# Graph kernel on one core: the second part of the edge attributes in PSUM, and the third part made one tile earlier

## The chip, the core and the metric

One Trainium2 chip, one of its cores. The metric is the device time of one execution in microseconds (us). The kernel before has a median of 4978.46 us over three runs (4968.23 to 4983.56).

## The reference, cut to what matters

There are 12500 nodes with 16 features and 400000 edges, sorted by `dst`. Each edge has two numbers (`edge_attr_2`) and 16 attributes (`edge_attr_16`).

```python
dx = max(edge_attr_2[:, 0], 1e-6);  inv_dx = 1 / dx
slope_e = edge_attr_2[:, 1] * inv_dx
diff = (x[dst] - x[src]) * inv_dx[:, None]
d1 = segment_sum(diff, dst) - segment_sum(diff, src)
S = segment_sum(slope_e, dst)                     # the same for all 16 features
u = x - clip(dt, 0.01, 2) * (x * d1 + g * S)
x = layernorm(x + u)
x = layernorm(x + segment_sum(edge_attr_16, dst) / max(count(dst), 1))
```

## The kernel before, in words

The edges are cut into 125 chunks of 3200 (128 partitions times 25, `J = 25`). Work runs in stages of one chunk, two stages to a pass of a loop. A stage has 25 tiles of 128 edges on TensorE.

For each tile, VectorE writes a one-hot row block of the source node's high bits (`hi_hot`, L1080, a ring of 13 tiles), and TensorE multiplies it with the "spread" payload of the tile (8 matmuls, L687 and L692) into `ps_src`, which is the sum by `src` and stays in PSUM for the whole kernel. In the same stage, between those matmuls, TensorE does two other things: from tile 6 on it fetches the `dst` rows of the chunk after the next (`take_row`, L624, into the banks of `ps_x`), and from tile 11 on it sums the payload of the next chunk by `dst` (`take_sum`, L641, into `ps_w`); the last of those sums falls in tile 19. Ahead of tile 11 it waits for `parts_ready`, which says that the next chunk's payload is split into its three bf16 parts (`parts_mem`).

VectorE prepares the next chunk while it makes the one-hots of this one. The order of its pieces is a table written out by hand, `PIECES`: after the one-hot of tile j it runs the pieces listed for j. A stage of VectorE begins with `add_window` (L1030), which adds the finished `dst` sums of the chunk to the running total and waits for `win_sum_ready`, which TensorE sends with its last `take_sum`. The pieces that matter here:

- `attr_left` (tile 6, L1016): attributes minus their first bf16 part, which ScalarE has made (L547). The result is `attr_rest`. ScalarE turns it into the second bf16 part (L549).
- `attr_parts` (tile 10, L935): `attr_rest` minus the second part, the third bf16 part.
- `pay` (tile 7, L956): the scaled difference, in PSUM; ScalarE makes its first part (L531).
- `scale` (tile 9, L959 to L967): the largest value of an edge, cut to a power of two; a reduce and four small steps, each of which waits for the one before by the semaphore `dve_step`.
- `scaled` (tile 10, L970): the payload times that power, into bank 1 of `ps_x`; ScalarE makes `halves` from it (L535).
- `left` and `parts` (tiles 11 and 12, L973, L977, L982): the other two parts of the payload; L982 sends `parts_ready`.

GpSimd only gathers: 25 indirect DMAs a chunk fetch the rows of the source nodes (L456). Ahead of every fifth it waits until TensorE has finished with enough tiles (`hi_hot_free`), so that the gather runs a bounded distance ahead. SyncE loads the other inputs; it refills the attributes once `attr_left` is done, and the source indices once VectorE has read them.

Bank 1 of `ps_x` holds rows of `take_row` until VectorE has added them up at tile 2; then it is free until `scaled` is written, and TensorE writes rows there again only after `parts_ready` (`BANK_AT`, tile 11).

Of the kernel before, what the change touches and what calls it, by code (L numbers as in the profile page):

```python
# [5 lines left out]
def gnn_kernel(nc, x, src, dst, edge_attr_16, edge_attr_2, dt_in, g_in, out):  # L6
    f32, bf16, f16, i32 = mybir.dt.float32, mybir.dt.bfloat16, mybir.dt.float16, mybir.dt.int32
    ALU = mybir.AluOpType
# [5 lines left out]
    P = 128  # L14
    NODES, F = x.shape
    EDGES = src.shape[0]
    J = 25
# [44 lines left out]
    with ctx:  # L62
        def sb(name, shape, dt):
            return ctx.enter_context(nc.sbuf_tensor(name, shape, dt))
# [4 lines left out]
        def sem(name):  # L69
            return ctx.enter_context(nc.semaphore(name))  # L70
# [5 lines left out]
        a16 = sb("a16", [P, 2, J * F], f32)  # L76
# [11 lines left out]
        dst_rel = sb("dst_rel", [P, 2, J], f32)  # L88
# [8 lines left out]
        dx = sb("dx", [P, J], f32)  # L97
        w = sb("w", [P, J], f32)
        x_dst_more = sb("x_dst_more", [P, J, F], f32)
        attr_rest = sb("attr_rest", [P, J, F], f32)  # L100
        slope = sb("slope", [P, J], f32)
        PARTW = SPL * V
        parts_mem = sb("parts_mem", [P, J * PARTW + P - PARTW], bf16)
        parts = parts_mem[:, 0:J * PARTW].rearrange("p (j k v) -> p j k v", k=SPL, v=V)
# [5 lines left out]
        scale = sb("scale", [P, 2, J], f32)  # L110
# [45 lines left out]
        scaled = ps_x[:, 1, 0:J * F].rearrange("p (j f) -> p j f", f=F)  # L156
        left = ps_x[:, 2, 0:J * (F + 1)].rearrange("p (j v) -> p j v", v=F + 1)
# [52 lines left out]
        attr1_ready = sem("attr1_ready")  # L210
# [64 lines left out]

        HALF = LO // 2

        turned_src = ps_src[:, :, :].rearrange("p q (h m) -> p (q h) m", m=P)

        def fin_bank(h, half):  # L280
# [16 lines left out]
        def stats(q, i=None):  # L297
# [19 lines left out]
        EARLY = 3  # L317
        LATE_AT = {2: 1, 3: 1, 8: 2}
        PIECES = {2: ["x_of_dst"], 3: ["x_in", "rel2"], 4: ["dst_hot"], 5: ["diff"], 6: ["attr_left", "dst_hot"], 7: ["pay", "lo"],
                  8: ["dst_hot"], 9: ["scale", "dst_hot"], 10: ["scaled", "attr_parts"], 11: ["left", "dst_hot"], 12: ["parts"], 14: ["dst_rel"],  # L320
                  15: ["spread"], 16: ["spread"], 18: ["spread"], 19: ["spread"], 22: ["spread"], 23: ["spread"], 24: ["slope"]}
        FIRST_PIECES = {0: ["dst_rel", "slope"]}
        SECOND_PIECES = {0: ["attr_left", "rel2"] + ["dst_hot"] * 5 + ["attr_parts", "dst_rel", "x_of_dst", "x_in", "lo", "diff", "pay", "scale", "scaled", "left", "parts",
                            "slope"] + ["spread"] * 6}
        FIRST_HALF = ["dst_rel", "slope"]
        A_STEPS, B_STEPS, W_STEPS = 2, 21, 3
        NSTEP = A_STEPS + B_STEPS + W_STEPS

        HOTS_FREE, HOTS_READY = 5, 2
# [149 lines left out]
        def _(act):  # L479
# [42 lines left out]
            def finish(n, k, b, first=False):  # L522

                further_rows(n)
                if not first:
                    attr_parts(n, k, b)
                if isinstance(n, int) and n == 0:
                    act.wait_ge(lo_ready, 1)
                    nc.scalar.copy(lo_rows[:, :, :, :], bc(lo_hot[:, :, :], 3, F)).then_inc(lo_rows_ready, 1)
                act.wait_ge(pay_ready, n + 1)  # L530
                nc.scalar.copy(parts[:, :, 0, 0:F + 1], pay[:, :, :]).then_inc(part0_ready, 1)  # L531
                act.wait_ge(scaled_ready, n + 1)
                if not (isinstance(n, int) and n == 0):
                    act.wait_ge(spread_ready, n * FIVES)
                nc.scalar.copy(halves[:, :, 0, :], scaled[:, :, :]).then_inc(half0_ready, 1)  # L535
                act.wait_ge(left_ready, n + 1)
                nc.scalar.copy(parts[:, :, 1, 0:F + 1], left[:, :, :]).then_inc(part1_ready, 1)  # L537
                if not (isinstance(n, int) and n == 0):
                    act.wait_ge(lo_ready, n + 1)
                    nc.scalar.copy(lo_rows[:, :, :, :], bc(lo_hot[:, :, :], 3, F)).then_inc(lo_rows_ready, 1)  # L540

            def attr_parts(m, k, b, first=False):

                act.wait_ge(a16_loaded[b], k * 32 + 32)
                if not first:
                    act.wait_ge(window_done, m)
                nc.scalar.copy(parts[:, :, 0, F + 1:2 * F + 1], a16[:, b, :].rearrange("p (j f) -> p j f", f=F)).then_inc(attr0_ready, 1)  # L547
                act.wait_ge(attr_left_ready, m + 1)
                nc.scalar.copy(parts[:, :, 1, F + 1:2 * F + 1], attr_rest[:, :, :]).then_inc(attr1_ready, 1)  # L549

            def node_hot(m, b):

# [228 lines left out]
        def _(dve):  # L781
            v = nc.vector
            count = [0]

            def step(ins):
                count[0] += 1
                ins.then_inc(dve_step, 1)
# [111 lines left out]
            def finish(n, k, b, piece, base_step):  # L899
# [32 lines left out]
                if piece == "attr_parts":  # L932
                    dve.wait_ge(attr_left_ready, n + 1)
                    dve.wait_ge(attr1_ready, n + 1)
                    v.tensor_tensor(parts[:, :, 2, F + 1:2 * F + 1], attr_rest[:, :, :], parts[:, :, 1, F + 1:2 * F + 1], ALU.subtract)  # L935
                if piece == "lo":
                    if isinstance(n, int) and n == 0:
                        dve.wait_ge(src_loaded[0], 32)
# [71 lines left out]
                if piece == "attr_left":  # L1010
                    attr_left(n, b)

            def attr_left(m, b):

                dve.wait_ge(attr0_ready, m + 1)
                v.tensor_tensor(attr_rest[:, :, :], a16[:, b, :].rearrange("p (j f) -> p j f", f=F),  # L1016
                                parts[:, :, 0, F + 1:2 * F + 1], ALU.subtract).then_inc(attr_left_ready, 1)

            def add_window(n, b, base_step):
# [219 lines left out]
```

## Time and profile before

| | before |
|---|---|
| median of three runs | 4978.46 us |
| the profiled execution's own time | 4984.18 us |
| its span, first to last instruction | 4982.3 us |
| mean granted TensorE clock | 0.979 |
| TensorE busy with matmuls | 4512.5 us, 91% |
| VectorE busy | 3860.1 us, 77% |
| GpSimd busy | 3298.0 us, 66% |
| ScalarE busy | 1432.5 us, 29% |

The profiled execution took 1.9 us more than its span, and lies 5.7 us over the median of the runs. A view of groups gives, for each source line, how often it ran, its total and mean time, and how long its engine stood idle just before it and what ended that idle time. A view of waits gives the same idle time sorted by who was waited for; there "issue" means that nothing the profile shows ended it, and "remote" that the semaphore came, but from no instruction that had just ended. The timeline gives single instructions.

### The profile page before, as it was taken

Reading aid. Unit: us, or ns where it says so; the run is one execution under the profiler, and the core shown is the slowest. Engines: PE = TensorE matmul, PEld = TensorE weight load, DVE = VectorE, ACT = ScalarE, POOL = GpSimd, SP = SyncE. Lnnn points to the kernel's source line nnn. Section 1 sums busy time; section 2 is a strip of 40 time slices with the busy share of each in tenths; the row PEclk is TensorE's granted clock in tenths of the full one; section 3 lists DMA queues with packets and bytes.
Section 4 is the critical chain, followed back from the end, with each engine's and each line's share of the span. In section 5 each row is a group of like instructions: output and inputs, shape, how many; then the busy total and the mean of one; then the engine's idle time right before and its main releaser. Section 6 shows DMA issues by size and latency. Waiting matters only on the chain. (4 is left out here: it accounts for less than half of the span.)

```text
span 4982.3 us, 76767 instructions
## 1 busy us (share of the span) xinstructions
PE 4512.5 (91%) x31389; PEld 1048.4 (21%) x12640; DVE 3860.1 (77%) x9123; ACT 1432.5 (29%) x1018; POOL 3298.0 (66%) x3133
## 2 busy tenths in 40 slices
PE   3799999999999999999999999999999999999997
PEld 1122222222222222222222222222222222222222
DVE  5687878777777787777777777778787777777787
ACT  3222323232222322223222323223222323233220
POOL 5666666766676666666676666666666667766660
PEclk9999999999999999999999999999999999999998
DMA  3111111111111111111111111111111111111110
GB/s 75 32 32 32 38 33 32 32 38 31 33 32 32 32 39 32 32 32 38 33 32 32 32 39 32 32 32 38 33 32 32 38 33 32 31 32 39 32 29 7
DMA packets 282291, 167.84 MB, mean 34 GB/s; under 512 B 180650, under 2 KB 265774, under 8 KB 282024
## 3 DMA queue, kind: packets, MB, share of 16 engines
q1 hardware_dynamic: 181798, 139.83, 9.5%
q0 software_dynamic: 100000, 25.80, 5.8%
q10 hardware_dynamic: 476, 2.01, 0.1%
q8 instruction: 7, 0.11, 0.0%
q14 instruction: 10, 0.08, 0.0%
HBM read 164.55 MB, written 2.81 MB: 34 GB/s over the span
## 5 line engine op out<-in xcount | busy, mean ns | idle before, releaser
L456 POOL DMA_INDIRECT x_src<-in_x_dram,src_i x3125 | 3291.5, 1053 | 1557.0 <-issue 866.9
L692 PE MATMUL ps_src<-hi_hot,spread_lo 128*128 128x392 bf16 (+1 forms) x18750 | 4195.7, 331 | 79.2 <-issue 76.4
L1080 DVE TENSOR_SCALAR hi_hot<-col_h,hi_f,scale 128x1564 bf16<-128x1564 f16 x3125 | 2155.9, 709 | 174.0 <-remote 76.4
L687 PE MATMUL ps_src<-hi_hot,spread_lo 128*128 128x392 bf16 x6250 | 2071.5, 331 | 236.3 <-issue 113.4
L687 PEld LDWEIGHTS ps_src<-hi_hot,spread_lo 128*128 128x128 f16 x6250 | 620.8, 99 | 2119.4 <-issue 1887.9
L557 ACT ACTIVATE nodes_mem<-rel_all,row_neg 128x3200 bf16<-128x3200 f16 x125 | 370.3, 2962 | 1936.0 <-remote 1552.7
L1059 DVE TENSOR_TENSOR spread_lo<-spread_lo,halves 128x640 f16<-128x640 f16 x1250 | 602.2, 490 | 71.0 <-PE ps_src L692 51.5
L624 PE MATMUL ps_x<-xwin,nodes_mem 112*128 112x48 bf16 x3125 | 581.3, 189 | 71.4 <-DVE parts_mem L982 49.5
L1030 DVE TENSOR_TENSOR dst_sum<-dst_sum,ps_w 102x64 f32 x125 | 27.8, 222 | 719.6 <-remote 629.7
L641 PEld LDWEIGHTS ps_w<-dst_hots,parts_mem 128*128 128x128 bf16 x3125 | 304.6, 98 | 1028.6 <-issue 964.5
L641 PE MATMUL ps_w<-dst_hots,parts_mem 128*128 128x64 bf16 x3125 | 439.6, 194 | 21.3 <-issue 21.2
L624 PEld LDWEIGHTS ps_x<-xwin,nodes_mem 112*128 112x128 bf16 x3125 | 303.4, 98 | 714.0 <-issue 650.1
L559 ACT ACTIVATE nodes_mem<-nodes_mem,ones 128x3200 bf16<-128x3200 bf16 x125 | 370.3, 2962 | 4.1
L540 ACT COPY spread_lo<-lo_hot 128x3200 f16<-128x3200 f16 x124 | 353.8, 2853 | 0.0
L535 ACT CAST halves<-ps_x 128x400 f16<-128x400 f32 x125 | 61.5, 492 | 680.9 <-DVE ps_x L970 395.9
L549 ACT CAST parts_mem<-attr_rest 128x400 bf16<-128x400 f32 x125 | 71.5, 572 | 587.4 <-issue 312.2
L883 DVE TENSOR_REDUCE ps_w<-ps_x 128x160 f32<-128x480 f32 x375 | 191.5, 568 | 34.3 <-remote 34.3
L996 DVE TENSOR_TENSOR dst_hots<-col_h,dst_rel 128x320 bf16<-128x320 f16 x625 | 195.6, 313 | 0.1
L537 ACT CAST parts_mem<-ps_x 128x425 bf16<-128x425 f32 x125 | 68.2, 546 | 126.9 <-DVE ps_x L973 68.6
L531 ACT CAST parts_mem<-ps_w 128x425 bf16<-128x425 f32 x125 | 68.3, 546 | 93.6 <-issue 52.0
L982 DVE TENSOR_TENSOR parts_mem<-ps_x,parts_mem 128x425 bf16<-128x425 f32 x125 | 75.4, 603 | 5.2 <-issue 0.9
L973 DVE TENSOR_TENSOR ps_x<-ps_w,parts_mem 128x425 f32<-128x425 f32 x125 | 74.7, 597 | 0.0
(139 smaller groups left out, 1244.4 us busy)
## 6 DMA issues: line engine op xcount, KB each, us to landing
rel_all<-rel_d SPq DMA_DIRECT2D x125, 800.0 KB
x_src<-in_x_dram,src_i POOLq DMA_INDIRECT x3125
a<-in_edge_attr_dram SPq DMA_DIRECT2D x125, 104.0 KB
a<-in_edge_attr_dram SPq DMA_DIRECT2D x125, 96.0 KB
src_i<-in_src_dram SPq DMA_DIRECT2D x125, 6.5 KB
src_i<-in_src_dram SPq DMA_DIRECT2D x125, 6.0 KB
dst_i<-in_dst_dram SPq DMA_DIRECT2D x125, 6.5 KB
dst_i<-in_dst_dram SPq DMA_DIRECT2D x125, 6.0 KB
```

The source lines that it names most:

```text
L456: nc.gpsimd.indirect_dma_start(x_src[:, b, j * F:(j + 1) * F], None, x[:, :], bass.IndirectOffsetOnAxis(ap=src_i[:, b, j:j + 1], axis=0)). ...
L540: nc.scalar.copy(lo_rows[:, :, :, :], bc(lo_hot[:, :, :], 3, F)).then_inc(lo_rows_ready, 1)
L557: nc.scalar.activation(node_of_dst[:, :, :], rel_all[:, :, :], ACT.Abs, bias=row_neg[:, 0:1], scale=1.0).then_inc(node_diff_ready, 1)
L559: nc.scalar.activation(node_of_dst[:, :, :], node_of_dst[:, :, :], ACT.Relu, bias=ones[:, 0:1], scale=-1.0).then_inc(node_hot_ready, 1)
L624: return nc.tensor.matmul(ps_x[:, j // PER, (j % PER) * SPL * F:(j % PER + 1) * SPL * F], nodes[0:WIN, j, :], window, start=True, stop=True)
L641: return nc.tensor.matmul(ps_w[:, part * PWIN:(part + 1) * PWIN], part_weights(j), dst_of_node[:, j, :], start=(j == lo), stop=(j == hi - 1))
L687: return nc.tensor.matmul(out_bank, weights, moving, start=False, stop=stop)
L692: return nc.tensor.add_instruction(mybir.InstMatmult(name=nc.get_next_instruction_name(), engine=pe.engine, start_tensor_calc=False, stop_ ...
L883: yield v.tensor_reduce(out_t[:, q * PER:q * PER + n, :], ps_x[:, q, 0:n * SPL * F].rearrange("p (j k f) -> p j f k", k=SPL, f=F), AX, ALU ...
L996: ins = v.tensor_tensor(dst_of_node[:, five, :].rearrange("p j (n t) -> p j n t", t=2), bc(col_h[:, 0:PWIN].rearrange("p (n t) -> p n t", ...
L1059: ins = v.tensor_tensor(spread[:, tiles, q, :, :], lo_rows[:, tiles, :, :], bc(halves[:, tiles, q, :], 2, LO), ALU.mult)
L1080: v.tensor_scalar(hi_hot[:, slot(j), 0:HOT], col_h[:, 0:HOT], hi_f[:, b, j:j + 1], scale[:, b, j:j + 1], ALU.is_equal, ALU.mult).then_inc( ...
```

## The change

From the second chunk on, `attr_rest` is no tensor of its own in SBUF; it is the same place in bank 1 of `ps_x` that `scaled` uses later in the stage. The first chunk keeps an SBUF tensor, now named `first_attr_rest`. Since `scaled` overwrites the place at tile 10, `attr_parts` moves from tile 10, behind `scaled`, to tile 9, ahead of `scale`, and now counts on `dve_step` (so a loop pass has one step more). Nothing else in the program differs; four lines are added, so line numbers behind them grow by four.

```diff
-        attr_rest = sb("attr_rest", [P, J, F], f32)
+        first_attr_rest = sb("first_attr_rest", [P, J, F], f32)
...
+        def attr_rest(m):
+
+            return first_attr_rest[:, :, :] if isinstance(m, int) and m == 0 else scaled
+
...
-                  8: ["dst_hot"], 9: ["scale", "dst_hot"], 10: ["scaled", "attr_parts"], 11: ["left", "dst_hot"], 12: ["parts"], 14: ["dst_rel"],
+                  8: ["dst_hot"], 9: ["attr_parts", "scale", "dst_hot"], 10: ["scaled"], 11: ["left", "dst_hot"], 12: ["parts"], 14: ["dst_rel"],
...
-        A_STEPS, B_STEPS, W_STEPS = 2, 21, 3
+        A_STEPS, B_STEPS, W_STEPS = 2, 22, 3
...
-                nc.scalar.copy(parts[:, :, 1, F + 1:2 * F + 1], attr_rest[:, :, :]).then_inc(attr1_ready, 1)
+                nc.scalar.copy(parts[:, :, 1, F + 1:2 * F + 1], attr_rest(m)).then_inc(attr1_ready, 1)
...
-                    v.tensor_tensor(parts[:, :, 2, F + 1:2 * F + 1], attr_rest[:, :, :], parts[:, :, 1, F + 1:2 * F + 1], ALU.subtract)
+                    step(v.tensor_tensor(parts[:, :, 2, F + 1:2 * F + 1], attr_rest(n), parts[:, :, 1, F + 1:2 * F + 1], ALU.subtract))
...
-                v.tensor_tensor(attr_rest[:, :, :], a16[:, b, :].rearrange("p (j f) -> p j f", f=F),
+                v.tensor_tensor(attr_rest(m), a16[:, b, :].rearrange("p (j f) -> p j f", f=F),
                                 parts[:, :, 0, F + 1:2 * F + 1], ALU.subtract).then_inc(attr_left_ready, 1)
```

VectorE's order in the first stage of a loop pass, before, from the one-hot of tile 9 to that of tile 11 (L959 to L967 is `scale`, L970 `scaled`, L935 `attr_parts`):

```order
L1080 TENSOR_SCALAR hi_hot<-col_h,hi_f,scale 128x1564
L959 TENSOR_REDUCE top<-ps_w 128x25 [waits part0_ready]
L902 REGISTER_ALU
L961 TENSOR_SCALAR top<-top 128x25 [waits dve_step]
...
L967 TENSOR_SCALAR scale<-top 128x25
L996 TENSOR_TENSOR dst_hots<-col_h,dst_rel 128x320
L1079 REGISTER_ALU
L1080 TENSOR_SCALAR hi_hot<-col_h,hi_f,scale 128x1564 [waits hi_hot_free]
L902 REGISTER_ALU
L970 TENSOR_TENSOR ps_x<-ps_w,unscale 128x400 [waits dve_step]
L935 TENSOR_TENSOR parts_mem<-attr_rest,parts_mem 128x25x16 [waits attr1_ready,attr_left_ready]
L1080 TENSOR_SCALAR hi_hot<-col_h,hi_f,scale 128x1564
```

VectorE's order at the same place of the changed program (L963 to L971 is `scale` now, L974 `scaled`, L939 `attr_parts`, L1084 the one-hot):

```order
L1084 TENSOR_SCALAR hi_hot<-col_h,hi_f,scale 128x1564
L939 TENSOR_TENSOR parts_mem<-ps_x,parts_mem 128x25x16 [waits attr1_ready,attr_left_ready]
L963 TENSOR_REDUCE top<-ps_w 128x25 [waits part0_ready]
L906 REGISTER_ALU
L965 TENSOR_SCALAR top<-top 128x25 [waits dve_step]
...
L971 TENSOR_SCALAR scale<-top 128x25
L1000 TENSOR_TENSOR dst_hots<-col_h,dst_rel 128x320
L1083 REGISTER_ALU
L1084 TENSOR_SCALAR hi_hot<-col_h,hi_f,scale 128x1564 [waits hi_hot_free]
L906 REGISTER_ALU
L974 TENSOR_TENSOR ps_x<-ps_w,unscale 128x400 [waits dve_step]
L1084 TENSOR_SCALAR hi_hot<-col_h,hi_f,scale 128x1564
```

One instruction moved up past the reduce, four small steps, a `dst_hot`, a one-hot and `scaled`; the two one-hots at the ends of the piece have the same work ahead of them as before. On TensorE, GpSimd and SyncE the order is unchanged; on ScalarE one source operand is in PSUM instead of SBUF.

## Rows read from the trace of the kernel before

**Rows 1.** The page: busy us of each engine, share of the span, instructions.

```profile
PE 4512.5 (91%) x31389; PEld 1048.4 (21%) x12640; DVE 3860.1 (77%) x9123; ACT 1432.5 (29%) x1018; POOL 3298.0 (66%) x3133
```

**Rows 2.** Waits, whole span: who waited for whom, total us, times, longest.

```profile
DVE dst_sum L1030 <- remote: 629.7, 97, 8.9
...
PE ps_src L687 <- DVE parts_mem L982: 62.4, 68, 1.0
...
DVE top L961 <- DVE top L959: 39.5, 64, 0.7
```

**Rows 3.** VectorE's groups by line and form: count | total us, mean ns.

```profile
L970 DVE TENSOR_TENSOR ps_x<-ps_w,unscale 128x400 f32<-128x400 f32 x125 | 71.5, 572 | 0.0
...
L1016 DVE TENSOR_TENSOR attr_rest<-a,parts_mem 128x400 f32<-128x400 f32 x125 | 70.8, 566 | 1.9 <-ACT parts_mem L547 1.9
L935 DVE TENSOR_TENSOR parts_mem<-attr_rest,parts_mem 128x400 bf16<-128x400 f32 x125 | 70.5, 564 | 0.0
```

**Rows 4.** VectorE's timeline, tiles 9 to 12 of one stage: start, length, [idle before].

```profile
2409.17 0.68 DVE L1080 TENSOR_SCALAR hi_hot<-col_h,hi_f,scale 128x1564 bf16<-128x1564 f16 x1
2409.77 0.56 DVE L959 TENSOR_REDUCE top<-ps_w 128x25 f32<-128x400 f32 x1
2410.90 0.18 DVE L961 TENSOR_SCALAR top<-top 128x25 int32<-128x25 int32 x1 [0.56 <-DVE top L959]
...
2412.83 0.56 DVE L935 TENSOR_TENSOR parts_mem<-attr_rest,parts_mem 128x400 bf16<-128x400 f32 x1
...
2415.24 0.56 DVE L977 TENSOR_TENSOR halves<-ps_x,halves 128x400 f16<-128x400 f32 x1
2415.84 0.60 DVE L982 TENSOR_TENSOR parts_mem<-ps_x,parts_mem 128x425 bf16<-128x425 f32 x1
```

**Rows 5.** ScalarE's timeline in the same stage.

```profile
2405.50 0.57 ACT L549 CAST parts_mem<-attr_rest 128x400 bf16<-128x400 f32 x1 [3.40 <-issue]
...
2413.02 0.49 ACT L535 CAST halves<-ps_x 128x400 f16<-128x400 f32 x1 [5.65 <-DVE ps_x L970]
```

**Rows 6.** TensorE's timeline, tiles 8 and 11 of the same stage.

```profile
2410.90 0.34 PE L687 MATMUL ps_src<-hi_hot,spread_lo 128*128 128x392 bf16 x1 [0.92 <-DVE hi_hot L1080]
...
2416.59 0.33 PE L687 MATMUL ps_src<-hi_hot,spread_lo 128*128 128x392 bf16 x1 [1.00 <-DVE parts_mem L982]
```

**Rows 7.** GpSimd's timeline around tile 8 of the same stage.

```profile
2408.09 0.94 POOL L456 DMA_INDIRECT x_src<-in_x_dram,src_i  x1 [0.30 <-issue]
2411.82 0.94 POOL L456 DMA_INDIRECT x_src<-in_x_dram,src_i  x1 [2.79 <-PE ps_src L692]
2413.07 1.14 POOL L456 DMA_INDIRECT x_src<-in_x_dram,src_i  x1 [0.30 <-issue]
```

**Rows 8.** Timelines: the stage's last `dst` sum, its use, and GpSimd's last gather.

```profile
2428.94 0.19 PE L641 MATMUL ps_w<-dst_hots,parts_mem 128*128 128x64 bf16 x1
2433.37 0.22 DVE L1030 TENSOR_TENSOR dst_sum<-dst_sum,ps_w 102x64 f32 x1 [6.27 <-remote]
2431.82 0.95 POOL L456 DMA_INDIRECT x_src<-in_x_dram,src_i  x1 [0.30 <-issue]
```

**Rows 9.** Timelines of a later stage: L961, last sum, its use, last gather.

```profile
3991.77 0.30 DVE L961 TENSOR_SCALAR top<-top 128x25 int32<-128x25 int32 x1
4009.93 0.19 PE L641 MATMUL ps_w<-dst_hots,parts_mem 128*128 128x64 bf16 x1
4016.48 0.22 DVE L1030 TENSOR_TENSOR dst_sum<-dst_sum,ps_w 102x64 f32 x1 [7.33 <-remote]
4013.36 0.94 POOL L456 DMA_INDIRECT x_src<-in_x_dram,src_i  x1 [0.30 <-issue]
```

**Rows 10.** Timelines: the first VectorE instruction of three other stages.

```profile
2357.50 0.22 DVE L1030 TENSOR_TENSOR dst_sum<-dst_sum,ps_w 102x64 f32 x1 [6.80 <-remote]
2395.84 0.22 DVE L1030 TENSOR_TENSOR dst_sum<-dst_sum,ps_w 102x64 f32 x1 [6.86 <-remote]
...
3977.25 0.22 DVE L1030 TENSOR_TENSOR dst_sum<-dst_sum,ps_w 102x64 f32 x1 [7.36 <-remote]
```

## The prediction

> **What bounds the kernel now.** I read the page first: TensorE carries matmuls for 91% of the span and VectorE works for 77% [rows 1]. So TensorE is the engine to fill, but VectorE feeds it, and the next view, the waits, says where the two meet. Three rows matter there [rows 2]. TensorE stood before tile 11 for L982, the last part of the payload, 68 times for 62.4 us in total, 0.92 us each. VectorE stood inside `scale`, between the reduce L959 and L961, 64 times for 39.5 us, 0.62 us each. And VectorE began its stage (L1030) 97 times after a wait that ended "remote", 629.7 us in total.
>
> Then the timeline of one stage, to see how these hang together. The reduce ends at 2409.77 + 0.56 = 2410.33, its result is all that L961 needs, and yet L961 starts at 2410.90 [rows 4]. In the same moment TensorE leaves a wait of 0.92 us for a one-hot [rows 6] that had ended at 2409.17 + 0.68 = 2409.85 [rows 4]. GpSimd had finished a gather at 2409.03, stood still, and started the next one only at 2411.82, released by TensorE [rows 7]. So around 2410.85 news of finished work comes through late, for three engines at once, while GpSimd pauses. The wait of L961 is a part of this and not a property of the reduce: in another stage L961 follows without a wait [rows 9].
>
> The same shows at the end of a stage, and there it decides. The last `dst` sum ends at 2429.13 and VectorE uses it at 2433.37, 4.24 us later; GpSimd's last gather before its pause ends at 2432.77, so VectorE starts 0.60 us after that [rows 8]. In the later stage the sum ends at 4010.12, is used at 4016.48, 6.36 us later, and the last gather ended at 4014.30, 2.18 us before [rows 9]. The delay behind the sum differs by 2.1 us. A stage of VectorE begins after GpSimd's pause, and the sum is ready well ahead of it. This is what I rest the forecast on: work that finishes earlier between tile 9 and tile 19 waits longer at the end of the stage.
>
> **The change, part by part.** `attr_left` writes PSUM instead of SBUF. It takes 566 ns; the nearest row with a PSUM output of 400 columns is L970, 572 ns [rows 3]. At +6 ns for 125 chunks that is +0.8 us of VectorE; the bound below is 0, since no row of this width is under 0.56. `attr_parts` reads PSUM instead of SBUF, 564 ns before [rows 3]; L977, with the same width and a PSUM source, takes 0.56 us [rows 4]. I take 0.
>
> The Trainium skill (VectorE: DVE Perf Modes, section on the TRN2 errata) would speak against this edit: it gives a PSUM source a fixed part of 120 cycles where an SBUF source has 58. By that, `attr_parts` would be an estimated 65 ns longer, 8 us over 125 chunks. L977 and L935 are level in the trace, so the measurement decides.
>
> ScalarE's second copy (L549) reads PSUM: 0.57 us now, and L535, a copy of the same width from PSUM with a plain output, takes 0.49 [rows 5], so between 0 and -0.08 us a chunk, -10 us of ScalarE at most. It ends at 2406.07, 3.7 us before tile 9 needs it, and ScalarE then waits for other work, so none of it is on the path: 0.
>
> The move. `attr_parts` keeps its two waits, but at its new place they cost nothing: ScalarE makes the second part (ended 2406.07) before the payload part for which the reduce waits anyway. Behind it on VectorE stand the reduce, the four small steps, a `dst_hot`, the one-hot of tile 10 and `scaled`, all later by 0.56 us where nothing else holds them. Who waits for these: TensorE takes one-hots in pairs, 10 with 11, and 11 has the same work ahead of it as before; ScalarE makes `halves` from `scaled`, at 2413.02 to 2413.51, and L977 needs it at 2415.24 [rows 4, 5], so 1.73 us of cover less 0.56 leaves 1.17. The refill of attributes hangs on `attr_left`, which does not move, so SyncE and its queue see nothing new. TensorE writes bank 1 only after `parts_ready`: no new wait either. GpSimd's order is untouched.
>
> What the move gives: in the 64 stages with a wait before L961, the release came from outside, at 2410.87. `attr_parts` now runs from about 2409.77 to 2410.33 and the reduce to 2410.9, into the time that was idle. The wait falls from 0.62 us to nearly nothing, and with `attr_parts` gone behind `scaled`, L982 ends about 0.5 us sooner. On VectorE that is 39.5 us less about 2.5 that stay (0.04 us for each step on its semaphore), 37 us; in 61 stages nothing.
>
> The sum on the path: of those 37 us TensorE can take up at most what it lost before tile 11, 62.4 us, so all of it could pass to tile 11, and tile 19 with it. But the last sum was already 4.24 us early. It will be some 4.7 us early, and L1030 still follows GpSimd's pause. I take 0 of the 37, and keep 37 as the lower end. 4984.18 us of the profiled execution, less 5.7 to the median of the runs: 4978 us.
>
> **Rivals.** First, that the gain passes. If the release of L1030 follows the last sum by a fixed time after all, the 64 stages shorten by 0.58 us each: 4984 - 37 = 4947, or 4941 on the median's scale. For it: in the stage of 2433 the chain closes, L1030 to L982 to the last sum to L1030, with no other visible wait than these. Against it: the later stage of [rows 9], whose delay behind the sum is 2.1 us longer.
>
> Second, that GpSimd gets shorter. `attr_parts` loses one of two SBUF inputs. A gather that began at 2413.07, inside `attr_parts` (2412.83 to 2413.39), took 1.14 us where its neighbour took 0.94 [rows 4, 7]. If the 0.20 us goes in every stage, and GpSimd's gathers set the stage: 125 x 0.20 = 25 us, 4959, or 4953 on the median's scale. Against it: a one-hot will stand at that place, and gathers may be stretched by those too. The Trainium skill (SBUF — State Buffer, section Who interferes with whom) states this as a rule: a VectorE instruction with two SBUF inputs contends with a GpSimd instruction that reads SBUF, one with a single SBUF input doesn't. The same section lets one-operand instructions in the two-port mode contend as well, which is what a one-hot may be.
>
> Third, slower: the stages fall out of step. The stage from 2357.50 to 2395.84 lasts 38.34 us, the one from 3977.25 to 4016.48, where L961 has no wait, 39.23 [rows 9, 10]. If filling the idle half microsecond shifts VectorE's one-hots against the gathers so that the pause at tile 8 is no longer met, the 64 stages go from the first kind to the second: 64 x 0.89 = 57 us, 5041, or 5035 on the median's scale; half of them, 5007. It decides from the point where GpSimd no longer stops ahead of tile 8. For it: nothing but that pause tells the two kinds apart in the rows. Against it: GpSimd's pause at 2409.03 lies ahead of everything that moves.
>
> That the change does not do what it says, because the wait in `scale` moves along behind the reduce, would leave 4978 too.
>
> **How the numbers follow.** No change (the gain is given back as a longer wait at the stage's start, or the wait moves along): 0.45, its own range 4964 to 4993. The gain passes: 0.20. Shorter gathers: 0.15. Out of step: 0.20. Less than 0.3%, 15 us, can't be told from no change here. So faster 0.35, same 0.45, slower 0.20. The range reaches to the full gain and over half of the loss: 4938 to 5020. I predict 4978 us.
>
> **What would show it.** Right: the waits of L961 for L959 fall from 39.5 us to under 10, TensorE's waits for L982 shrink, and the time from the last sum to L1030 grows by about half a microsecond while the stage keeps its 38.3 us. Wrong, first rival: that delay keeps its 4.2 us and stages last 37.8. Second: GpSimd's mean gather falls under its present length by 8 ns or more and its waits don't grow. Third: more stages of 39.2 us, and fewer pauses of GpSimd ahead of tile 8. If L961 still waits 0.5 us behind a later reduce, the release is tied to the reduce and my reading of it is wrong.

## The result and the profile after

The changed kernel has a median of 5039.75 us in six runs (5034.06 to 5043.35), the kernel before one of 4982.63 in six runs of the same chip: a ratio of 1.0117, 95% interval 1.0102 to 1.0131. It is 1.2% slower; the forecast was no change, 4978 us, and the range ended at 5020. The profiled execution took 5046.70 us, its span 5044.9, with a mean granted TensorE clock of 0.957 (0.979 before).

The first part of the page, to be held against [rows 1]:

```profile
PE 4571.7 (91%) x31389; PEld 1061.9 (21%) x12640; DVE 3887.5 (77%) x9123; ACT 1429.4 (28%) x1018; POOL 3236.7 (64%) x3133
```

This one line already says where the time went. TensorE does the same 31389 matmuls, but they take 4571.7 us and not 4512.5: 59.2 us more. The span grew by 5044.9 - 4982.3 = 62.6 us. So TensorE's time without work grew by only 3.4 us, from 469.8 to 473.2. The matmuls themselves became slower. The two large groups of TensorE, before and then after (busy us, mean ns of one, idle time just before):

```profile
L692 PE MATMUL ps_src<-hi_hot,spread_lo 128*128 128x392 bf16 (+1 forms) x18750 | 4195.7, 331 | 79.2 <-issue 76.4
```

```profile
L696 PE MATMUL ps_src<-hi_hot,spread_lo 128*128 128x392 bf16 (+1 forms) x18750 | 4241.3, 334 | 89.9 <-issue 88.8
```

The waits of after, whose first and later rows answer to [rows 2]:

```profile
POOL x_src L460 <- PE ps_src L696: 766.3, 308, 31.9
...
DVE dst_sum L1034 <- remote: 390.4, 56, 9.0
...
DVE dst_sum L1034 <- PE ps_w L645: 237.0, 55, 6.7
...
PE ps_src L691 <- issue: 134.4, 176, 2.5
...
PE ps_src L696 <- issue: 88.8, 201, 1.6
...
PE ps_w L645 <- issue: 45.8, 66, 1.9
...
PE ps_src L691 <- DVE parts_mem L986: 4.0, 4, 1.0
...
DVE top L965 <- DVE top L963: 0.8, 4, 0.2
```

What the change was made of did happen. The wait inside `scale`, 39.5 us before, is 0.8 us (L965), and TensorE's wait for the last part of the payload, 62.4 us, is 4.0 us (L986). Here is the same place as [rows 4] in a stage of after; `attr_parts`, the reduce and its first user now follow each other without a gap:

```profile
1104.62 0.57 DVE L939 TENSOR_TENSOR parts_mem<-ps_x,parts_mem 128x400 bf16<-128x400 f32 x1
1105.11 0.56 DVE L963 TENSOR_REDUCE top<-ps_w 128x25 f32<-128x400 f32 x1
1105.70 0.18 DVE L965 TENSOR_SCALAR top<-top 128x25 int32<-128x25 int32 x1
```

But TensorE got nothing of the 58 us that it no longer waits for L986. Its idle time with the ending "issue", which means that no wait in the profile explains it, grew. These rows of before are the partners of the three "PE ... issue" rows above:

```profile
PE ps_src L687 <- issue: 113.4, 179, 3.7
...
PE ps_src L692 <- issue: 76.4, 182, 1.1
...
PE ps_w L641 <- issue: 21.2, 32, 1.3
```

From 211.0 to 269.0 us, 58.0 more. A fourth row of this kind, L624 before and L628 after, grows from 18.1 to 37.7 us, while the waits for one-hots fall from 59.0 to 42.1. So the idle time has moved to another place, and there it lies closer together. TensorE's timeline at the end of a stage of after, only the rows with a stop:

```profile
1087.03 0.19 PE L645 MATMUL ps_w<-dst_hots,parts_mem 128*128 128x64 bf16 x1 [1.80 <-issue]
...
1087.73 0.33 PE L696 MATMUL ps_src<-hi_hot,spread_lo 128*128 128x392 bf16 x1 [0.34 <-issue]
...
1088.44 0.49 PE L696 MATMUL ps_src<-hi_hot,spread_lo 128*128 128x392 bf16 x2 [0.38 <-issue]
...
1089.16 0.23 PE L645 MATMUL ps_w<-dst_hots,parts_mem 128*128 128x64 bf16 x1 [0.23 <-issue]
...
1090.56 0.49 PE L691 MATMUL ps_src<-hi_hot,spread_lo 128*128 128x392 bf16 x1 [1.17 <-issue]
```

Five stops, 3.92 us together, between 1085.23 and 1090.56; the first three, 2.52 us, lie ahead of 1088.5. This is the granted clock of that stretch, in a view of windows (start and end, length, busy us of each engine, PEclk, DMA share, GB/s):

```profile
1085.00:1089.00 4.00, 1.41 (x7) 0.19 (x2) 0.00 (x0) 0.00 (x0) 2.85 (x3) 1.00 0.06 6
1089.00:1095.80 6.80, 5.47 (x18) 0.81 (x6) 4.24 (x11) 4.87 (x2) 2.36 (x3) 0.50 0.15 44
1095.80:1099.00 3.20, 3.20 (x21) 0.45 (x5) 3.20 (x11) 1.51 (x2) 2.59 (x3) 0.99 0.55 186
```

TensorE idles for more than half of the first stretch, and the clock is at its lower level, 1.2 instead of 2.4 GHz, through the second, which begins ahead of the last stop. There a matmul takes twice as long: 18 matmuls need 5.47 us, while 21 of a similar mix need 3.20 in the third.

Windows from one L1034 to the next show it stage by stage:

```profile
1052.91:1091.05 38.14, 31.07 (x219) 0.97 0.11 18
1091.05:1131.51 40.46, 39.66 (x265) 0.94 0.14 32
1131.51:1170.04 38.53, 37.08 (x264) 1.00 0.15 34
1170.04:1208.42 38.38, 32.27 (x226) 0.96 0.16 34
1208.42:1244.81 36.39, 36.39 (x253) 0.95 0.15 35
1244.81:1288.01 43.20, 38.42 (x259) 0.96 0.14 31
```

The first stage has 7.07 us of idle time (38.14 - 31.07) and the fifth none, and PEclk leaves 1.00 in five of six. In before the same view reads:

```profile
2319.32:2357.50 38.18, 35.31 (x253) 1.00 0.15 34
2357.50:2395.84 38.34, 35.29 (x252) 1.00 0.16 34
2395.84:2433.37 37.53, 34.46 (x248) 1.00 0.17 37
2433.37:2473.24 39.87, 35.48 (x236) 0.91 0.14 31
```

The stages that I had read for the prediction (2357 and 2395) are of the kind in which 3.05 us of idle time are spread and the clock stays up. A fall is a stretch of time at the lower level. The table has the falls of the whole trace, and the mean length of a stage (one L1030 or L1034 to the next, the 118 from the fifth on) with and without a fall that begins in it; in brackets how much of it TensorE is idle:

| kernel | falls | us at the lower level | stages with a fall | their mean us (idle) | stages without | their mean us (idle) |
|---|---|---|---|---|---|---|
| before | 33 | 215 | 31 | 39.25 (3.77) | 87 | 38.43 (2.35) |
| after | 65 | 435 | 60 | 40.05 (4.65) | 58 | 38.18 (0.80) |

Twice as many stages have a fall, and the idle time has gathered in these. The table says where the falls lie, not what they cost: a stage with a fall is the longer one because TensorE idles longer in it, and part of the slow work lies in the stage behind it. The cost stands in the sums over the 118 stages. TensorE works 141 us at the lower level before and 267 after; 126 us more at half rate are an estimated 63 us of delay. Its busy time there grows by 52.7 us, its idle time by 4.2.

### The profile page after: what moved, and what is told of

It is laid out like the page before. It is cut to its first block and busy times, and to the rows that moved or that the text cites. A ratio compares the mean times of both kernels' runs of the same rounds, so it can differ in the third digit from the quotient of the medians.

```text
span 5044.9 us, 76767 instructions
## 1 busy us (share of the span) xinstructions
PE 4571.7 (91%) x31389; PEld 1061.9 (21%) x12640; DVE 3887.5 (77%) x9123; ACT 1429.4 (28%) x1018; POOL 3236.7 (64%) x3133
## 5 line engine op out<-in xcount | busy, mean ns | idle before, releaser
L696 PE MATMUL ps_src<-hi_hot,spread_lo 128*128 128x392 bf16 (+1 forms) x18750 | 4241.3, 334 | 89.9 <-issue 88.8
L460 POOL DMA_INDIRECT x_src<-in_x_dram,src_i x3125 | 3230.2, 1034 | 1679.4 <-issue 863.8
L1084 DVE TENSOR_SCALAR hi_hot<-col_h,hi_f,scale 128x1564 bf16<-128x1564 f16 x3125 | 2179.3, 717 | 274.9 <-PE ps_src L696 151.0
L628 PE MATMUL ps_x<-xwin,nodes_mem 112*128 112x48 bf16 x3125 | 583.2, 189 | 92.8 <-DVE parts_mem L986 50.9
L1034 DVE TENSOR_TENSOR dst_sum<-dst_sum,ps_w 102x64 f32 x125 | 27.8, 222 | 672.2 <-remote 390.4
L628 PEld LDWEIGHTS ps_x<-xwin,nodes_mem 112*128 112x128 bf16 x3125 | 305.3, 99 | 726.0 <-issue 664.7
L553 ACT CAST parts_mem<-ps_x 128x400 bf16<-128x400 f32 x124 | 66.8, 539 | 693.2 <-DVE ps_x L1020 486.8
L986 DVE TENSOR_TENSOR parts_mem<-ps_x,parts_mem 128x425 bf16<-128x425 f32 x125 | 75.4, 603 | 5.2 <-DVE halves L981 0.9
L551 ACT CAST parts_mem<-a 128x400 bf16<-128x400 f32 x125 | 69.6, 557 | 27.6 <-DVEq L1053 23.7
```

The source lines that it names most:

```text
L460: nc.gpsimd.indirect_dma_start(x_src[:, b, j * F:(j + 1) * F], None, x[:, :], bass.IndirectOffsetOnAxis(ap=src_i[:, b, j:j + 1], axis=0)). ...
L628: return nc.tensor.matmul(ps_x[:, j // PER, (j % PER) * SPL * F:(j % PER + 1) * SPL * F], nodes[0:WIN, j, :], window, start=True, stop=True)
L696: return nc.tensor.add_instruction(mybir.InstMatmult(name=nc.get_next_instruction_name(), engine=pe.engine, start_tensor_calc=False, stop_ ...
L1084: v.tensor_scalar(hi_hot[:, slot(j), 0:HOT], col_h[:, 0:HOT], hi_f[:, b, j:j + 1], scale[:, b, j:j + 1], ALU.is_equal, ALU.mult).then_inc( ...
```

## Experiments

The chips differ (medians of the kernel before lie between 4877 and 4993 us), so every ratio is with the kernel before on the same chip, and falls are compared within a chip where I had a profile of both.

### The two halves of the change

Only the move, with the tensor left in SBUF:

```diff
-                  8: ["dst_hot"], 9: ["scale", "dst_hot"], 10: ["scaled", "attr_parts"], 11: ["left", "dst_hot"], 12: ["parts"], 14: ["dst_rel"],
+                  8: ["dst_hot"], 9: ["attr_parts", "scale", "dst_hot"], 10: ["scaled"], 11: ["left", "dst_hot"], 12: ["parts"], 14: ["dst_rel"],
```

> attr_rest stays in SBUF; only attr_parts moves from tile 10 to tile 9, ahead of scale. If the move alone is the cause (it fills the idle time behind the reduce, and the even stages of 38.3 us are lost): 5025 to 5050 us, no waits of L961 over 0.4 us. If the place in PSUM is the cause: 4970 to 4995 us.

Measured: 4928.62 against 4887.62 us, ratio 1.0088 (1.0070 to 1.0106).

Only PSUM. `scaled` overwrites the place, so `attr_parts` must run ahead of it; here it does so in tile 10, and it is `scaled` that comes 0.56 us later than before:

```diff
-                  8: ["dst_hot"], 9: ["attr_parts", "scale", "dst_hot"], 10: ["scaled"], 11: ["left", "dst_hot"], 12: ["parts"], 14: ["dst_rel"],
+                  8: ["dst_hot"], 9: ["scale", "dst_hot"], 10: ["attr_parts", "scaled"], 11: ["left", "dst_hot"], 12: ["parts"], 14: ["dst_rel"],
...
-                    settle_here("unscale")
+                    settle_here()
```

> attr_rest lives in PSUM as in the changed kernel, but attr_parts stands at tile 10 right ahead of scaled, so that the reduce of tile 9 has nothing new ahead of it. If the move is the cause: 4970 to 4995 us, with the wait behind the reduce still there in some 60 stages of 125. If the place in PSUM is the cause: 5025 to 5050 us.

Measured: 4930.89 us, 1.0084 (1.0066 to 1.0102).

The changed kernel with an unused subtract of the same size behind `scaled`, so that what follows in the stage comes at its time of before:

```diff
-                  8: ["dst_hot"], 9: ["attr_parts", "scale", "dst_hot"], 10: ["scaled"], 11: ["left", "dst_hot"], 12: ["parts"], 14: ["dst_rel"],
+                  8: ["dst_hot"], 9: ["attr_parts", "scale", "dst_hot"], 10: ["scaled", "spacer"], 11: ["left", "dst_hot"], 12: ["parts"], 14: ["dst_rel"],
...
+                if piece == "spacer":
+                    v.tensor_tensor(first_attr_rest[:, :, :], first_attr_rest[:, :, :], parts[:, :, 1, F + 1:2 * F + 1], ALU.subtract)
```

> The changed kernel, with one more subtract of the same size (0.56 us, both inputs in SBUF, result unused) at tile 10 where attr_parts stood, so that the payload's parts are as late as they were where the wait is filled, and 0.56 us later elsewhere. If the sooner end of the parts is what lost the even stages: they come back, 4970 to 4995 us. If filling the time behind the reduce is what lost them, whatever follows: 5030 to 5070 us. If VectorE's work simply counts, 125 x 0.56 = 70 us on top: about 5110 us.

Measured: 4912.40 us, 1.0048 (1.0030 to 1.0066), with 15 falls in its profile, where move_only has 36 and psum_only 42. With one instruction more on VectorE the changed kernel is faster than either of its halves. So the loss hangs on where VectorE's work stands in time, not on how much of it there is. The move alone is enough for a loss; that psum_only, which moves only `scaled`, loses as much is not explained by the move.

On this chip the clock does not explain the losses. I have no profile of before from it, but the mean granted clock of each run: 0.971 to 0.980 in six runs of before, 0.973 to 0.976 in the four of move_only, 0.973 to 0.979 in those of psum_only, and 0.981 to 0.990 in those of after_spacer. So 0.5 to 0.9% were lost at a clock that was no lower than before. As the span is TensorE's busy and idle time, this leaves longer idle time; without a profile of before I can't show where.

### The gathers

First both kernels once more, unchanged, for a second pair of profiles on another chip:

> The kernel before, unchanged, for a profile from the chip on which the next ones run. Both theories: 4880 to 4985 us, whichever chip it is, with over half of the stages alike and within 0.4 us of each other.

> The changed kernel again, beside the kernel before. Out of step: 1.0 to 1.3% over the kernel before on this chip too. If the loss belongs to the first chip alone: within 0.3%.

Measured: after_again 1.0119 (1.0102 to 1.0136). before_again has 33 falls, and 30 stages with one of 40.06 us and 88 without of 37.95; after_again 61 falls, 57 stages of 40.45 and 61 of 37.91. TensorE's busy time is 4494.7 us in the one and 4569.6 in the other, 74.9 more, of the 80.5 us by which the two profiled executions differ. In all runs of this chip the mean granted clock is 0.972 to 0.982 before and 0.957 to 0.961 after.

Then one gather a chunk instead of 25 within the loop (the other source rows are those of an earlier chunk, and VectorE's wait for the gathers counts accordingly), in both kernels:

```diff
-                for j in range(J):
+                for j in range(J if pace is None else 1):
```

> The kernel before with one gather a chunk in the loop instead of 25 (the other rows of x_src are left as they are, so the sums by diff are not the reference's). If GpSimd's gathers hold back the news of TensorE's finished sums: VectorE's L1030 follows the last sum within 0.3 us in nearly all stages, no wait of L961 over 0.4 us, stages of 34 to 36 us, 4500 to 4700 us in all. If the delay is TensorE's own: the delay stays at 4 to 5 us and the time above 4800 us.

> The changed kernel with one gather a chunk in the loop instead of 25. If the loss comes by way of the gathers' pauses: within 0.3% of the kernel before with one gather a chunk. If the move or the place in PSUM costs VectorE or TensorE time by itself: slower than that by 1%, some 45 us.

Measured: 4452.07 and 4459.03 us. Two stages of few_after, as windows with TensorE's busy time:

```profile
2405.32:2439.81 34.49, 34.49 (x252) 1.00 0.11 32
2439.81:2474.30 34.49, 34.49 (x252) 1.00 0.10 32
```

In both kernels each of the 118 stages takes these 34.49 us, TensorE has no idle time in it, the delay behind the last `dst` sum is 0.13 us, and neither the wait of `scale` nor a fall occurs. So the held-back news, the idle time and the falls all come with the gathers, which cost some 520 us, and without them neither the PSUM operands nor the order costs anything in a stage. The 7 us between the two single runs, 0.16%, lie outside these stages.

### Other places and paces

Gathers released one by one and not in fives, in both kernels:

```diff
-                    if pace is not None and j % GROUP == 0:
+                    if pace is not None:
```

> The kernel before, but GpSimd waits for TensorE's tiles ahead of every gather of the loop, not of every fifth, so that gathers come one a tile (every 1.4 us) and not in runs of 5 to 20 at 1.25 us. If long runs of gathers hold back the news of finished sums: delays behind the last sum under 1 us in most stages, 4500 to 4850 us. If it is the number of gathers and not their rhythm: within 1% of the kernel before. If the waits cost GpSimd more than they give: slower than before.

> The changed kernel with the same pacing. If the loss came by way of the runs' rhythm: within 0.3% of the kernel before with the same pacing. If the move or the place in PSUM has a price of its own: over 1% slower than that.

Measured: 1.0013 (1.0000 to 1.0027) and 1.0008 (0.9995 to 1.0022), with 48 and 39 falls. At this pace the two kernels are level, and no faster than before: the mean delay behind the last sum is 2.04 us in one_before, not under 1, and the 4500 to 4850 us that went with it missed. So the loss does not appear where each gather is released by itself. The changed kernel with its gathers in fives was not run on this chip.

The kernel before with an unused subtract of 0.56 us at tile 13:

```diff
-                  8: ["dst_hot"], 9: ["scale", "dst_hot"], 10: ["scaled", "attr_parts"], 11: ["left", "dst_hot"], 12: ["parts"], 14: ["dst_rel"],
+                  8: ["dst_hot"], 9: ["scale", "dst_hot"], 10: ["scaled", "attr_parts"], 11: ["left", "dst_hot"], 12: ["parts"], 13: ["nudge"], 14: ["dst_rel"],
...
+                if piece == "nudge":
+                    v.tensor_tensor(attr_rest[:, :, :], attr_rest[:, :, :], parts[:, :, 1, F + 1:2 * F + 1], ALU.subtract)
```

> The kernel before with one more subtract on VectorE at tile 13 (0.56 us, result unused), behind the parts, where VectorE is ahead of TensorE by several tiles and idles later in the stage. If any small shift of VectorE's work takes the stages out of step with the gathers: 0.4 to 1.3% slower. If only the place behind the reduce matters: within 0.3% of the kernel before.

Measured: 1.0016 (1.0003 to 1.0029), 36 falls. So not any shift by half a microsecond loses 1%.

### The move alone, beside a profile of before

before_third is the kernel before, move_again the kernel of move_only, both without a further edit.

> The kernel before once more, for a profile on the chip of the next three runs. Clock theory (the time that is lost is that of the stages in which TensorE's granted clock falls): about 30 falls to half clock, as in its two other profiles, or fewer if this chip is faster. It says nothing against a rival by itself; it is what the next three are held against.

> The kernel before with attr_parts at tile 9, the tensor in SBUF as before; a repeat beside a profile of before on the same chip. It lost 0.9% before. Clock theory: the loss is the number of extra falls times about 2 us, so with 0.9% (44 us) some 20 falls more than the profile of before in this call. Order theory (a stage of the new order is simply longer, clock or not): about the same number of falls, and the stages without a fall longer by 0.3 to 0.4 us.

Measured: move_again 1.0118 (1.0101 to 1.0134), just what the whole change lost on two other chips. The page lines of before_third and move_again:

```profile
PE 4500.4 (91%) x31389; PEld 1047.9 (21%) x12640; DVE 3875.9 (78%) x9123; ACT 1432.8 (29%) x1018; POOL 3327.2 (67%) x3133
```

```profile
PE 4554.7 (91%) x31389; PEld 1059.4 (21%) x12640; DVE 3874.0 (77%) x9123; ACT 1433.0 (28%) x1018; POOL 3224.8 (64%) x3133
```

TensorE's busy time grows by 54.3 us, with spans of 4960.8 and 5031.2. There are 35 and 55 falls; 31 stages of 40.08 us and 87 of 37.99 become 49 of 40.78 and 69 of 37.81. The order theory asked for longer stages without a fall, by 0.3 to 0.4 us; they are 0.18 shorter. In all runs of this chip the mean granted clock is 0.969 to 0.981 before and 0.960 to 0.969 with the move. So here, too, most of the loss is slow matmuls, and PSUM adds nothing to it that can be seen. But this is the kernel of move_only, which lost 0.9% on its chip at the clock of before. So the move must have a second way to cost time, and only the one by the clock is shown.

Two kernels with GpSimd's groups of gathers released two tiles earlier or later than before:

```diff
-            AHEAD, GROUP = 10, 5
+            AHEAD, GROUP = 8, 5
```

> The kernel before, each group of five gathers released two tiles earlier (AHEAD 8). Phase theory (news is held back in a run of gathers, so what counts is where in the stage GpSimd pauses): the time moves by more than 0.3%, to either side, and the delay from the last dst sum to its use changes by a microsecond or more. Rival (the phase of the release doesn't matter, because GpSimd lags behind it anyway): within 0.3% of before.

> The kernel before, each group of five gathers released two tiles later (AHEAD 12), so that a run begins 2 to 4 us ahead of the last dst sum where GpSimd keeps up. Phase theory: the sum is then seen early in a run, the delay falls from about 4.5 us to under 3, and the kernel gains up to 1%; at the least it moves by more than 0.3%. Rival (the phase doesn't matter): within 0.3% of before. Both could hold back a gather that diff needs, which would show as a wait of VectorE for the gathers; then it is slower for that reason alone.

Measured: 1.0037 (1.0022 to 1.0052) and 1.0021 (1.0011 to 1.0031), 50 and 46 falls. In ahead12 the delay from the last sum to L1030 did fall, from a mean of 3.50 us in before_third to 2.61, and still nothing was gained. That delay is not what sets the time. Whether the place of the pauses matters stays unclear, as both effects are near the bound of what a run can tell.

### Does idle time make the clock fall?

So far falls and idle time only occur together. In the kernel with one gather a chunk there is neither, so there idle time can be put in by hand: TensorE waits ahead of a tile until GpSimd, set off by the end of the tile before, has written some columns to an unused place.

```diff
+        PAUSES = {16: 6}
...
+            def pauses(c):
+                for tile, times in PAUSES.items():
+                    pool.wait_ge(hi_hot_free, c * J + (LEAD + tile))
...
+                    for t in range(times):
+                        last = nc.gpsimd.iota(scratch[:, t, :], pattern=[[1, 784]], base=0, channel_multiplier=0,
+                                              allow_small_or_imprecise_dtypes=True)
+                    last.then_inc(pause_done, 1)
...
+                    if begin and j in PAUSES:
+                        pe.wait_ge(pause_done, c * len(PAUSES) + (list(PAUSES).index(j) + 1))
                     tile(c, j, not finish and j == J - 1, finish, begin)
```

The other two have `{16: 3}` and `{12: 2, 16: 2, 20: 2}`.

> The same, one pause a stage of three writes, about 2.2 us: 4452 + 270 = 4722 us by idle time alone. Clock theory: between none and a fall a stage, so up to 4930; which of the two says whether a stop of the length seen in the stages of the changed kernel is enough by itself. Rival: no falls, 4722.

> The kernel before with one gather a chunk (no stage of it had a fall of the clock or idle time of TensorE), plus one pause of TensorE a stage: ahead of tile 16 it waits until GpSimd has written 784 columns six times. At 1.43 us for 1568 columns in the profile of before that is some 4.4 us of idle time a stage, 122 stages, 540 us: 4452 + 540 = 4990 us if idle time is all that it costs. Clock theory (idle time in one piece makes the granted clock fall, and the matmuls behind it run at half rate): a fall in nearly every stage, each 3.41 us at half clock, so 1.7 us more a stage, 205 us, and 5200 us in all; TensorE's busy time grows by those 205 us. Rival (falls and long idle stretches have another cause in common, such as the gathers): few falls, 4990 us.

> The same, with the same six writes of GpSimd a stage in three pauses of two, ahead of tiles 12, 16 and 20: about the same idle time in pieces of 1.5 us. Clock theory, in the form that it is the piece that counts: few falls and about 5000 us, less than pause_one by some 200. If only the sum of idle time in a stage counts, as many falls as in pause_one and the same time as there.

Measured: 4834.67, 5314.73 and 5661.96 us. They ran on another chip than few_before, and like it they leave out all but one gather a chunk. The waits show how long the pauses were; in this order pause_half, pause_one and pause_three:

```profile
PE ps_src L704 <- POOL scratch L473: 353.5, 122, 3.2
```

```profile
PE ps_src L704 <- POOL scratch L473: 622.5, 122, 5.4
```

```profile
PE ps_src L704 <- POOL scratch L473: 742.9, 366, 2.2
```

And the large group of matmuls in each, whose mean in few_before is 328 ns:

```profile
L709 PE MATMUL ps_src<-hi_hot,spread_lo 128*128 128x392 bf16 (+1 forms) x18750 | 4124.5, 329 | 0.6 <-issue 0.6
```

```profile
L709 PE MATMUL ps_src<-hi_hot,spread_lo 128*128 128x392 bf16 (+1 forms) x18750 | 4283.6, 339 | 1.4 <-issue 1.4
```

```profile
L709 PE MATMUL ps_src<-hi_hot,spread_lo 128*128 128x392 bf16 (+1 forms) x18750 | 4419.1, 347 | 0.4 <-issue 0.4
```

| kernel | idle time put in, us | TensorE busy, us | more than few_before | falls |
|---|---|---|---|---|
| few_before | 0 | 4334.9 | | 3 |
| pause_half | 122 x 2.90 | 4364.2 | 29.3 | 7 |
| pause_one | 122 x 5.10 | 4577.0 | 242.1 | 124 |
| pause_three | 366 x 2.03 | 4795.8 | 460.9 | 243 |

One pause of 2.90 us a stage costs itself and 0.2 us. One of 5.10 costs itself and 2.0 us more. The timeline and the windows of pause_one show this second cost: the pause ends at 2442.25, and the matmuls behind it run at the lower level, 15 in 3.40 us, where a little later 30 take 3.30.

```profile
2442.25 0.51 PE L704 MATMUL ps_src<-hi_hot,spread_lo 128*128 128x392 bf16 x1 [5.10 <-POOL scratch L473]
```

```profile
2430.00:2437.15 7.15, 7.15 (x64) 2.37 (x34) 6.67 (x14) 0.00 (x0) 0.00 (x0) 1.00 0.02 1
2442.25:2445.65 3.40, 3.40 (x15) 0.85 (x8) 0.00 (x0) 0.00 (x0) 0.95 (x1) 0.50 0.03 2
2445.70:2449.00 3.30, 3.30 (x30) 1.09 (x15) 0.00 (x0) 1.19 (x1) 0.00 (x0) 1.00 0.00 0
```

So idle time does make the granted clock fall, with no run of gathers in sight: the rival of a common cause is out. The idea that the length of the single piece decides is out too: pauses of 2.03 us, each shorter than the lone 2.90 of pause_half that brings no falls, bring two a stage where three of them stand four tiles apart, and cost more than one of 5.10. So stops that lie close together can do what no one of them does, as those of after's timeline do, where 2.52 us in three stops lie ahead of the fall and the longest is 1.80; the 3.05 us that before spreads over a stage leave the clock up. A sum of idle time that brings a fall does not come out of these runs, as 2.90 us in one piece mostly bring none.

## Why the prediction was wrong

**Right: what happens at the place itself.** The wait of L961 fills (0.8 us left, under 10 forecast), and TensorE's waits for the last part vanish. So the release was not tied to the reduce.

**Right: the operands in PSUM cost next to nothing.** The groups of after that answer to [rows 3]:

```profile
L1020 DVE TENSOR_TENSOR ps_x<-a,parts_mem 128x400 f32<-128x400 f32 x124 | 71.5, 577 | 0.0
L939 DVE TENSOR_TENSOR parts_mem<-ps_x,parts_mem 128x400 bf16<-128x400 f32 x124 | 70.1, 566 | 0.0
```

566 ns against 564 for `attr_parts`, 577 against 566 for `attr_left`, 1.6 us together. The 65 ns that I had estimated from the Trainium skill (VectorE: DVE Perf Modes, section on the TRN2 errata) don't appear. move_again, without PSUM, loses the same 1.2%.

**Wrong: "I take 0 of the 37", since the sum "will be some 4.7 us early, and L1030 still follows GpSimd's pause".** The delay behind the sum did not grow by half a microsecond; its mean over 118 stages fell from 3.74 to 2.20 us ([rows 8, 9] have 4.24 and 6.36), and L1034 is released 55 times by the sum itself, 19 times before. So nothing was given back there as the step had it, and ahead12 shows that a shorter delay is no gain either. The step took the stage's end on VectorE for what sets the time, though TensorE was busy for 91% of the span. The right account goes by TensorE: span = its busy time + its idle time. The 58 us of stops at tile 11 came back as "issue" stops elsewhere, gathered together, so its idle time stayed; and its busy time, which no step of the sum let vary, rose by 59 us, as more of its work fell behind gathered stops, at the lower clock. The granted clock stood in the profile of before, 0.979 as a mean, and 0.91 in the stage of 2433.37. I read the stages that keep 1.00.

**Out of step, the third rival: right in size by luck, wrong in its mechanism.** It gave 5035 us at a chance of 0.20, and 5039.75 came. It had put 0.89 us on the difference between a stage of 38.34 and one of 39.23, and let 64 stages go from the one to the other. But its long stage has no fall of the clock (1.00), so its price is not that of the falls:

```profile
3977.25:4016.48 39.23, 36.76 (x258) 1.00 0.15 33
```

Nor did GpSimd pause less: it waits for TensorE 308 times over all tiles, 283 before. What came is another kind of stage, 60 of them and not 31, in which the stops gather and the clock falls. That the range ended at 5020, half-way into this rival, had no ground in the rows, where nothing excluded the whole of it.

**The first rival, that the gain passes**, failed as the sum did: the mean of the 118 stages grew from 38.65 to 39.13 us, and did not fall by 0.3, which is 0.58 in half of them.

**The second, shorter gathers, is half right.** GpSimd's groups of after, move_again and psum_only, in this order:

```profile
L460 POOL DMA_INDIRECT x_src<-in_x_dram,src_i x3125 | 3230.2, 1034 | 1679.4 <-issue 863.8 <-PE ps_src L696 766.3 <-remote 43.7
```

```profile
L456 POOL DMA_INDIRECT x_src<-in_x_dram,src_i x3125 | 3218.3, 1030 | 1677.6 <-issue 861.3 <-PE ps_src L692 733.6 <-remote 77.4
```

```profile
L460 POOL DMA_INDIRECT x_src<-in_x_dram,src_i x3125 | 3304.9, 1058 | 1495.7 <-issue 886.6 <-PE ps_src L696 537.0 <-remote 66.6
```

A gather fell from 1053 ns to 1034, by more than the 8 that I had asked for. But GpSimd took it as longer waits for TensorE (639.8 us before, 766.3 after), so it is no gain. What the rival read in one gather holds for many. In before, 80 gathers start while `attr_parts` runs (L935, two SBUF inputs) and last 1251 ns in the mean; the 79 that start in L982, one of whose two inputs is in PSUM, last 944, as the gather that starts with the L982 of [rows 4]:

```profile
2415.84 0.94 POOL L456 DMA_INDIRECT x_src<-in_x_dram,src_i  x1 [0.30 <-issue]
```

The rule of the Trainium skill (SBUF — State Buffer, section Who interferes with whom), that a VectorE instruction with two SBUF inputs contends with a GpSimd instruction that reads SBUF and one with a single SBUF input does not, agrees with these two groups. The 80 cost some 25 us of GpSimd, as much as the rival had put on them. In after it is the move that takes this away: at tile 9 one single gather starts in `attr_parts`, as in move_again, which keeps both inputs in SBUF. The mean over all gathers says little of the rule, as more than half of them start in a one-hot (1751 of 3125 in before, 1105 ns); it is 1058 in psum_only, where `attr_parts` reads PSUM at tile 10, and 1058 in after_spacer, where it reads PSUM at tile 9 and the unused subtract stands at tile 10.

**What stays open.** Why TensorE stops at the end of a long run of gathers, with no wait in the profile (the run behind the stops shown ends at 1088.57): that the news of finished work, held back in such a run as with L961 and L1030, reaches it late fits, but it is only argued. Why the move, PSUM alone and after_spacer lose 0.5 to 0.9% on their chip at a clock no lower than before. And why just this shift gathers the stops: the experiments show that it does (move_again), that a subtract behind it leaves a smaller loss (after_spacer, on a chip where the whole change was not run) and that one at tile 13 does nothing (nudge13), not the rule behind it. No version with all its gathers beats the kernel before.

## What to carry to other kernels

Where TensorE fills nine tenths of the span, split the span into its busy and its idle time and let both vary: closing one of several small stops gains nothing if the stops that remain come together, and a rest that pulls the clock down is paid a second time in slow matmuls (2.0 us for 5.1 us of rest here). Read more than one chip: the same move lost 1.2% with a lower clock on one and 0.9% without it on another. Before forecasting, read the granted clock stage by stage, and price the stages in which it falls as a case of their own. A price that the rows bear out for a slower case belongs in the range whole.

## What the hardware showed

- One rest of TensorE of 2.90 us in every stage left the clock at its upper level in 114 of 118 stages. One of 5.10 us brought a fall in each of 118, of 3.41 us in 77 and 6.83 us in 41, which began at the end of the rest or up to 2.5 us ahead of it. Three of 2.03 us, four tiles apart, brought two falls a stage.
- Indirect gathers of 128 rows, 25 in a stage of 38 us, cost this kernel some 520 us, though they run on an engine that does nothing else: with one gather in their place the delay behind the last sum is 0.13 us in every stage, with 25 it is 3.74 us in the mean.
- A gather that starts while VectorE runs a subtract with two SBUF inputs lasts 1251 ns in the mean (80 of before, L935), one that starts in a subtract with one input in PSUM 944 (79, L982), and one that starts while VectorE idles 947 (540).
- Two chips ran the same moved kernel 1.2% and 0.9% slower than the kernel before: with a mean granted clock of 0.960 to 0.969 against 0.969 to 0.981 on the one, and of 0.973 to 0.976 against 0.971 to 0.980 on the other.
